# Band attention stepped by query tile with token 0 inside its last group, and the gate and expert parts of the mixture joined

### What does this kernel compute?

```python
def _L1_attn_a_ref(hidden_states, in_w_cls, in_b_cls, out_w_cls, out_b_cls, in_w_loc, in_b_loc, out_w_loc, out_b_loc):
    import jax, jax.numpy as jnp
    import numpy as np
    B, S, E, H, WIN = (2, 256, 128, 16, 16)
    D = E // H
    b, s, e = hidden_states.shape
    sq = s - 1
    scale = 1.0 / np.sqrt(D)
    wq, wk, wv = jnp.split(in_w_cls, 3, axis=0)
    bq, bk, bv = jnp.split(in_b_cls, 3, axis=0)
    q = (hidden_states[:, 0:1] @ wq.T + bq).reshape(b, 1, H, D)
    k = (hidden_states @ wk.T + bk).reshape(b, s, H, D)
    v = (hidden_states @ wv.T + bv).reshape(b, s, H, D)
    scores = jnp.einsum('bqhd,bkhd->bhqk', q * scale, k)
    attn = jax.nn.softmax(scores, axis=-1)
    ctx = jnp.einsum('bhqk,bkhd->bqhd', attn, v).reshape(b, 1, e)
    global_out = ctx @ out_w_cls.T + out_b_cls
    wq, wk, wv = jnp.split(in_w_loc, 3, axis=0)
    bq, bk, bv = jnp.split(in_b_loc, 3, axis=0)
    Q = (hidden_states[:, 1:] @ wq.T + bq).reshape(b, sq, H, D)
    K = (hidden_states @ wk.T + bk).reshape(b, s, H, D)
    V = (hidden_states @ wv.T + bv).reshape(b, s, H, D)
    qpos = jnp.arange(1, s)
    offs = jnp.arange(-WIN, WIN + 1)
    kidx = qpos[:, None] + offs[None, :]
    valid = (kidx >= 1) & (kidx < s)
    kidx_c = jnp.clip(kidx, 0, s - 1)
    Kw = K[:, kidx_c]
    Vw = V[:, kidx_c]
    scores = jnp.einsum('bqhd,bqwhd->bhqw', Q * scale, Kw)
    scores = jnp.where(valid[None, None, :, :], scores, -1e+30)
    attn = jax.nn.softmax(scores, axis=-1)
    ctx = jnp.einsum('bhqw,bqwhd->bqhd', attn, Vw).reshape(b, sq, e)
    local_out = ctx @ out_w_loc.T + out_b_loc
    return jnp.concatenate([global_out, local_out], axis=1)

def _L1_ffn_ref(hidden_states, conf_w, conf_b, gate_w, up_w, down_w, wealth):
    import jax, jax.numpy as jnp
    import numpy as np
    E, K = (8, 2)
    x = hidden_states
    confidences = jax.nn.sigmoid(jnp.einsum('bsh,eh->bse', x, conf_w) + conf_b)
    bids = confidences * wealth
    top_bids, selected_experts = jax.lax.top_k(bids, K)
    sorted_bids = -jnp.sort(-bids, axis=-1)
    payments = jnp.broadcast_to(sorted_bids[..., K:K + 1], top_bids.shape)
    routing_weights = jax.nn.softmax(top_bids, axis=-1)
    combine = jnp.sum(jax.nn.one_hot(selected_experts, E, dtype=x.dtype) * routing_weights[..., None], axis=2)

    def ffn(gw, uw, dw):
        g = jnp.einsum('bsh,ih->bsi', x, gw)
        u = jnp.einsum('bsh,ih->bsi', x, uw)
        return jnp.einsum('bsi,hi->bsh', jax.nn.silu(g) * u, dw)
    expert_out = jax.vmap(ffn)(gate_w, up_w, down_w)
    output = jnp.einsum('ebsh,bse->bsh', expert_out, combine)
    return output

x = L0_attn_a_hidden_states                    # (2, 256, 128)
x = x + _L0_attn_a_ref(_layernorm(x), ...)    # delta rule
x = x + _L0_ffn_ref(_layernorm(x), ...)
x = x + _L0_attn_b_ref(_layernorm(x), ...)    # causal attention
x = x + _L0_ffn_ref(_layernorm(x), ...)
x = x + _L1_attn_a_ref(_layernorm(x), ...)    # band attention and token 0
x = x + _L1_ffn_ref(_layernorm(x), ...)       # mixture
x = x + _L1_attn_b_ref(_layernorm(x), ...)    # window attention
x = x + _L1_ffn_ref(_layernorm(x), ...)       # mixture
return x
```

### What was edited?

Band attention gets functions of its own. A step is now one query tile with all four heads of its group: two score products of two heads (up to 320 columns), two products that add the mask to two heads each, and one reduction over the four. The pairs of the second pass put both heads side by side into one bank, and one mask product serves both. There are 21 steps, and the pairs of a tile follow 5 steps after its scores. The products of zeros between the steps are gone. The products of token 0 stand in steps 16 to 18 and between the closing steps of the last group, and the output products have bank 2.

In the mixture the gate and moe parts are one part, without the meeting of engines between them. The 24 products of zeros are gone. In their place the gate products of the first 12 units (EARLY) run, in three banks in turn; ACT applies Silu to each and keeps it in a new buffer. The transposes of the weights stand ahead of the ninth of them, the row of expert 0 ahead of the eleventh. Units 0 to 11 then have only their up and down products.

```diff
--- before.py
+++ after.py
...
-DELTA_WORDS, WORK_WORDS = 25200, 15200
+DELTA_WORDS, WORK_WORDS = 25200, 15632
...
+EARLY = 12
...
+        sg_early = Arena(work, W.at).take(EARLY, L)
...
-                parts += [(s, "gate"), (s, "moe")]
+                parts += [(s, "moe")]
...
-            "band": dict(pre="lo", bias=True, warm=(256, 256)),
+            "band": dict(pre="lo", bias=True),
...
+        BAND_UNITS, BAND_PAIRS = G * NT, G * NT * 2
+        BAND_STEPS = BAND_UNITS + NT + 1
+
+        def band_pairs(n):
+
+            return [p for p in (2 * (n - NT - 1), 2 * (n - NT - 1) + 1) if 0 <= p < BAND_PAIRS]
+
+        def band_group(n, after):
+
+            g = (n - after) // NT
+            return g if (n - after) % NT == 0 and 0 <= g < G else None
+
+        BAND_ROWS, BAND_SUMS, BAND_SPREAD = NT, 2 * NT + 2, 2 * NT + 3
 
         def run_parts(eng, bodies):
...
+                def scores(n):
+                    g, qt = n // NT, n % NT
+                    if qt == 0:
+                        pe.wait_ge(*due("km_act", 2 * (g + 1)))
+                        pe.wait_ge(*due("km_pool", 2 * (g + 1)))
+                    if n >= 2:
+                        pe.wait_ge(*due("max_done", n - 1))
+                    a, e = band_range(qt)
+                    z = qt * (P + 2 * WIN)
+                    for jp in range(2):
+                        o = banks[:, 2 * (n % 2) + jp, 0:2 * (e - a)]
+                        mm(o, qs[:, g, qt * P:(qt + 1) * P], km[:, g % 3, 2 * jp:2 * jp + 2, a:e], stop=False)
+                        m = mm(o, ident_b[:, :], bc(mask_b["band_qk"][:, z:z + e - a], 1, 2), start=False)
+                    m.then_inc(sig["s1_ready"], 1)
+
...
+                def score_pair(p):
+                    g, kt, jp = p // (2 * NT), p % (2 * NT) // 2, p % 2
+                    if p % (2 * NT) == 0:
+                        pe.wait_ge(*due("qa_ready", g + 1))
+                    if p == 0:
+                        pe.wait_ge(*due("va_ready", 1))
+                    if p >= 2:
+                        pe.wait_ge(*due("p_ready", p - 1))
+                    a, e = band_range(kt)
+                    z, n = kt * (P + 2 * WIN), e - a
+                    o = banks[:, 4 + p % 2, 0:2 * n]
+                    for y in range(2):
+                        mm(o[:, y * n:(y + 1) * n], km[:, g % 3, 2 * jp + y, kt * P:(kt + 1) * P], qa[:, g % 2, a:e],
+                           start=(y == 0), stop=False)
+                    mm(o, ident_b[:, :], bc(mask_b["band_kq"][:, z:z + n], 1, 2), start=False).then_inc(sig["s2_ready"], 1)
+
+                def weigh_values(q):
+                    g, kt = q // NT, q % NT
+                    pe.wait_ge(*due("p_ready", 2 * q + 2))
+                    if kt == 0 and g >= 1:
+                        pe.wait_ge(*due("cs_ready", g))
+                    a, e = band_range(kt)
+                    n = e - a
+                    for j in range(J):
+                        m = mm(cx[32 * j:32 * j + 32, a:e], va[:, kt, J * g + j, :],
+                               pt_band[:, (2 * q + j // 2) % 4, j % 2 * n:(j % 2 + 1) * n],
+                               start=(kt == 0), stop=(kt == NT - 1))
+                    m.then_inc(sig["pv_done"], 1)
+
...
+                def token_query_and_keys():
+                    pe.wait_ge(*due("max_done", BAND_UNITS))
+                    mm(banks[:, 1, 0:1], w["cl_w"][:, 0:P], h[:, 0:1]).then_inc(sig["cl_proj"], 1)
+                    mm(banks[:, 0, :], w["cl_w"][:, P:2 * P], h).then_inc(sig["cl_proj"], 1)
+
+                def token_values():
+                    for t in range(NT):
+                        m = mm(banks[:, 2, t * P:(t + 1) * P], h[:, t * P:(t + 1) * P], w["cl_w"][:, 2 * P:3 * P])
+                    m.then_inc(sig["cl_proj"], 1)
+
+                def token_scores():
+                    pe.wait_ge(*due("cl_step", 2))
+                    pe.wait_ge(*due("cl_evac", 1))
+                    mm(banks[0:H, 3, :], cl_bd, cl_k).then_inc(sig["cl_ps"], 1)
+
+                def token_weights():
+                    pe.wait_ge(*due("cl_step", 7))
+                    for t in range(NT):
+                        m = pe.transpose(banks[:, 0, t * H:(t + 1) * H], cl_p[:, t * P:(t + 1) * P], ident[0:H, 0:H])
+                    m.then_inc(sig["cl_ps"], 1)
+
+                def token_context():
+                    pe.wait_ge(*due("cl_evac", 3))
+                    for t in range(NT):
+                        m = mm(banks[:, 1, 0:H], cl_v[:, t, :], cl_pt[:, t, :], start=(t == 0), stop=(t == NT - 1))
+                    m.then_inc(sig["cl_ps"], 1)
+
+                def token_out():
+                    pe.wait_ge(*due("cl_step", 10))
+                    mm(banks[:, 1, 32:33], w["cl_wo"], cl_c[:, 1:2]).then_inc(sig["cl_ps"], 1)
+
+                for i in range(4):
+                    project(i)
+                fill(FILL_KEYS, six[1])
+                for n in range(BAND_STEPS):
+                    if n < BAND_UNITS:
+                        scores(n)
+                    if n < 4:
+                        project(4 + n)
+                    if n == 4:
+                        project_values()
+                    if band_group(n, BAND_ROWS) is not None:
+                        maxima_to_rows(band_group(n, BAND_ROWS))
+                    for p in band_pairs(n):
+                        score_pair(p)
+                        if p % 2 == 1 and p >= 3:
+                            weigh_values((p - 3) // 2)
+                    if band_group(n, BAND_SUMS) is not None:
+                        sum_weights(band_group(n, BAND_SUMS))
+                    if band_group(n, BAND_SPREAD) is not None:
+                        spread_sums(band_group(n, BAND_SPREAD))
+                    if n == BAND_UNITS:
+                        token_query_and_keys()
+                    if n == BAND_UNITS + 1:
+                        token_values()
+                    if n == BAND_UNITS + 2:
+                        token_scores()
+                weigh_values(BAND_PAIRS // 2 - 1)
+                for g in range(G - 1):
+                    project_out(g)
+                token_weights()
+                sum_weights(G - 1)
+                token_context()
+                spread_sums(G - 1)
+                token_out()
+                project_out(G - 1)
 
...
-            def gate(kind):
-
-                bids(six[5])
-                fill(FILL_GATE, six[4])
-                weights_to_rows(six[5])
-
             def moe(kind):
-
-                expert_row(cx[:, :], 0).then_inc(sig["wbc_ready"], 1)
                 NI = I_MOE // P
                 units = E_FF * NI
+
+                def early_gate(u):
+                    if u >= 3:
+                        pe.wait_ge(*due("silu_ready", u - 2))
+                    mm(six[2 * (u % 3)], w["mo_gate"][:, u * P:(u + 1) * P], h).then_inc(sig["early_ready"], 1)
 
                 def down(u):
                     pe.wait_ge(*due("act_ready", u + 1))
                     mm(mi[:, :], mo_down[:, u * P:(u + 1) * P], act_m[:, u % 3, :], start=(u == 0),
                        stop=(u == units - 1)).then_inc(sig["down_done"], 1)
 
+                bids(six[5])
+                for u in range(EARLY):
+                    if u == EARLY - 4:
+                        weights_to_rows(six[5])
+                    if u == EARLY - 2:
+                        pe.wait_ge(*due("wT_ready", 1))
+                        expert_row(cx[:, :], 0).then_inc(sig["wbc_ready"], 1)
+                    early_gate(u)
+                pe.wait_ge(down_loaded, 16)
                 for u in range(units):
                     e, i = u // NI, u % NI
                     if u >= 2:
                         pe.wait_ge(*due("act_ready", u - 1))
-                    mm(six[2 * (u % 2)], w["mo_gate"][:, u * P:(u + 1) * P], h)
+                    if u >= EARLY:
+                        mm(six[2 * (u % 2)], w["mo_gate"][:, u * P:(u + 1) * P], h)
...
+                def maxima(n):
+                    g, qt = n // NT, n % NT
+                    dve.wait_ge(*due("s1_ready", n + 1))
+                    a, e = band_range(qt)
+                    r = 2 * (n % 2)
+                    heads = banks[:, r:r + 2, 0:2 * (e - a)].rearrange("p b (y k) -> p b y k", y=2)
+                    out = mx[:, g % 2, qt * J:(qt + 1) * J].rearrange("p (b y) -> p b y", b=2)
+                    dve.tensor_reduce(out, heads, AX.X, ALU.max).then_inc(sig["max_done"], 1)
+
...
+                for i in range(4):
+                    split(i)
+                for n in range(BAND_STEPS):
+                    if n < BAND_UNITS:
+                        maxima(n)
+                    if n < 4:
+                        split(4 + n)
+                    if n < BAND_UNITS and n % NT == NT - 1:
+                        split_maxima(n // NT)
+                    if band_group(n, BAND_ROWS) is not None:
+                        add_maxima(band_group(n, BAND_ROWS))
```

(128 more changed lines are left out.)

140 lines of the change are left out of this document (99 added, 41 removed).

### Where does the old version spend its time?

The page is one execution under the profiler, slowest core; times in us unless marked ns, Lnnn a source line. Parts: engine busy times, 40 slices in busy tenths (PEclk is TensorE's granted clock), DMA queues, the critical chain, the costliest instruction groups (busy, mean ns, idle before and its releaser), DMA issues.

```text
span 1019.5 us, 10814 instructions; the slowest of 8 cores (1010.8 to 1019.5 us)
## 1 busy us (share of the span) xinstructions
PE 889.8 (87%) x4192; PEld 497.5 (49%) x4209; DVE 464.8 (46%) x947; ACT 325.9 (32%) x488; POOL 97.1 (10%) x112
## 2 busy tenths in 40 slices
PE   6787888839999889998899797997799989778998
PEld 3587754513454435654445433785344445543443
DVE  1165532355972435651786163552323336833332
ACT  1253102103465304441455412442122235532221
POOL 0075300021000001000100000100100023100000
PEclk9777956658999788997999988998799997999999
DMA  7920000000000000000000002000000000000000
GB/s 194 286 63 1 2 0 1 1 0 0 1 1 1 1 0 1 2 1 1 1 1 1 0 1 82 2 1 1 1 0 1 0 1 1 1 2 0 1 0 10
DMA packets 10551, 16.85 MB, mean 17 GB/s; under 512 B 4034, under 2 KB 7108, under 8 KB 9988
## 3 DMA queue, kind: packets, MB, share of 16 engines
q1 hardware_dynamic: 10500, 16.16, 5.4%
HBM read 15.89 MB, written 0.26 MB: 16 GB/s over the span
## 4 chain that ended last, share of the span: by engine, by line
PE 65%; DVE 13%; issue 5%; ACT 4%; POOL 1%; POOLq 0%; ACTq 0%; DVEq 0%; PEldq 0%
PE banks L628 63%; DVE work L1442 4%; ACT work L1806 2%; ACT L1806 1%; PE banks L733 1%; POOL work L2125 1%; DVE hT L1322 0%; DVE delta L1698 0%; ACT sq L1806 0%; POOLq L591 0%; DVE ident_b L1781 0%; ACT km L1806 0%; PE banks L904 0%; DVE work L1577 0%; DVE qa L1459 0%
## 5 line engine op out<-in xcount | busy, mean ns | idle before, releaser
L1806 ACT ACTIVATE work<-banks 128x512 f32<-128x512 f32 (+8 forms) x266 | 177.7, 679 | 306.4 <-PE banks L628 299.4
L628 PE MATMUL banks<-work,weights 128*128 128x512 f32 (+3 forms) x440 | 220.9, 623 | 7.2 <-DVE work L1577 2.3
L1442 DVE TENSOR_REDUCE work<-banks 128x1 f32<-128x512 f32 (+5 forms) x256 | 132.3, 544 | 49.4 <-PE banks L628 48.0
L628 PE MATMUL banks<-delta 128*128 128x128 f32 (+7 forms) x700 | 121.4, 358 | 23.3 <-DVE delta L1670 7.9
L628 PEld LDWEIGHTS banks<-work,weights 128*128 128x128 f32 (+2 forms) x440 | 82.7, 197 | 109.7 <-issue 93.2
L628 PEld LDWEIGHTS banks<-delta 128*128 128x128 f32 (+2 forms) x700 | 91.8, 223 | 50.1 <-issue 29.9
L628 PE MATMUL banks<-km,qs 128*128 128x512 f32 (+5 forms) x256 | 100.9, 417 | 7.2 <-DVE work L1442 2.7
L1636 DVE TENSOR_TENSOR work<-work,banks 128x512 f32<-128x512 f32 x64 | 43.9, 687 | 122.2 <-ACT work L1806 122.2
L628 PE MATMUL banks<-zeros_b 128*128 128x512 bf16 (+2 forms) x360 | 89.1, 340 | 1.7 <-issue 1.0
L628 PE MATMUL banks<-hT,weights 128*128 128x512 f32 x156 | 85.8, 642 | 1.7 <-PEq L591 1.0
L628 PE MATMUL banks<-qa,km 128*128 128x512 f32 (+5 forms) x256 | 73.2, 372 | 0.6 <-DVE qa L1459 0.2
(11 more groups left out here) (240 smaller groups left out, 868.0 us busy)
## 6 DMA issues: line engine op xcount, KB each, us to landing
weights<-in_mo_gate SPq DMA_DIRECT2D x1, 2048.0 KB
weights<-in_mo_up SPq DMA_DIRECT2D x1, 2048.0 KB
weights<-in_mo_down SPq DMA_DIRECT2D x1, 2048.0 KB, 8.6
weights<-in_ff_w SPq DMA_DIRECT2D x1, 1024.0 KB
delta<-in_de_taps SPq DMA_DIRECT2D x1, 768.0 KB, 6.0
delta<-in_levels SPq DMA_DIRECT2D x1, 320.0 KB, 5.7
delta<-in_band_qk SPq DMA_DIRECT2D x1, 320.0 KB
delta<-in_band_kq SPq DMA_DIRECT2D x1, 320.0 KB
```

The lines of the kernel that those rows point to most:

```text
L628: return pe.matmul(o, lhsT, rhs, start=start, stop=stop, skip_group_check=True)
L1442: dve.tensor_reduce(mx[:, g % 2, n:n + 1], s1[:, i % 2, 0:e - a], AX.X, ALU.max)\
L1806: return act.activation(o, i, fn, **k)
```

### How fast was the old version?

| what | before |
|---|---|
| measured time, median of 3 (us) | 1019.91 (1019.79 to 1020.66) |
| the profiled execution's own time (us) | 1021.32 |
| span of the slowest core, core 4 (us) | 1019.5 |
| PE busy (us, share) | 889.8 (87%) |
| PEld busy (us, share) | 497.5 (49%) |
| DVE busy (us, share) | 464.8 (46%) |
| ACT busy (us, share) | 325.9 (32%) |
| POOL busy (us, share) | 97.1 (10%) |
| mean granted clock of TensorE, core 4 | 0.879 |
| PE share of the chain that ended last | 65% |
| ACT table load, mean of 30 (ns) | 1283 |

### What was predicted before the run?

TensorE was taken to bound band attention and the mixture units, only passing time in the gate part. From 1019.9 us, 17 us for both mixtures and 15.5 us for band attention gave 987 us, range 973 to 1001 us (8 in 10).

### Faster or slower?

Faster: a run takes 3.0% less time than it did.

The changed kernel takes 990.04 us (median of 4 runs, 988.25 to 992.21), against 1020.28 us for the kernel before in the same series. The ratio is 0.9704, with a 95% interval from 0.9683 to 0.9725.

A forecast was written before the change was run, and what follows sets the result against it.

The forecast's parts named there:

- Gate products moved into the wait for the gate: Mixtures: twelve gate products, 11.3 us, leave the bound stretch for 8.3 us of zeros and idle; 8.5 us off each mixture.
- Two more table loads on ACT, one of them ahead of the weights: Mixture: Silu falls between two uses of the gate's function on ACT, costing about two more table loads of 1.283 us.
- The loop of band attention: Band attention: no zeros and double-width score and mask products take 7 us off; first exponential still waits for the projections.
- Token 0 spread over the last group: Band attention: token 0 ran alone for 11.6 us; about 3 us of TensorE work stays, so 8.5 us go.
- The zeros were credited as overlapped work that could go: Band attention: the 82 products of zeros go, credited with 19.3 us that overlaps other work; part of the loop's 7 us.
- Half clock in the loop: Band loop without zeros falls to 0.50, some 25 us more; mixtures give nothing: about 1024 us; slower by over 0.2%: 0.03.

### Why was the prediction right, and where its steps were off?

The forecast was 987 us, the time is 990.04 us. The main causes are two, shown by runs that separate them. The first is the gate products of twelve units in each mixture, moved into the wait for the gate: with this part of the change alone the kernel took 1002.5 us, 16.6 us less than before, and with only these products taken out of the wait again (parts still joined) both mixtures were back at 109.9 and 109.4 us, 19 us more than in the changed kernel. The second is band attention in steps of one tile with token 0 inside, 15.5 us in its stage, of which token 0 gives 5 us; the whole change takes 12.5 us less than the mixture part alone.

That the sum came within 3 us is in part luck. The terms of the forecast add up to 32.5 us (1019.9 to 987.4 us). On the slowest cores the three stages in question gave 35.6 us, 1.6 us came ahead of them, and window attention took 5.7 us back, which the forecast did not have, so that the spans differ by 31.5 us. Two terms inside band attention were off in opposite directions.

- **Gate products moved into the wait for the gate: 8.5 us for each mixture forecast, 9.8 and 8.9 us measured.** Right in its mechanism, with both of its sizes high. It had 11.3 us leave for twelve products, from 0.47 us for a matmul, and took 3 us off, which is 8.3 and not 8.5 us. The 1.88 us for four matmuls hold the tail of the last, of about 0.6 us; the four start 0.43 us apart, so a product takes 0.86 us and twelve of them 10.3 us. On the slowest cores the first up product of the first mixture starts 21.65 us behind the norm's square, where it was 20.43 us, and from it to the next norm's square it is 78.66 instead of 89.69 us: 11.0 less 1.2 us are the 9.8 us. Eleven gate products at 0.86 us are 9.4 us of these 11.0 us. The rest is half clock that fell away: two matmuls of the first unit ran in 1.9 us, and now four run in 1.88 us. Joining the parts did nothing that shows: joined, but with the zeros, the mixtures took 109.9 and 109.4 us.
- **Two more table loads on ACT, one of them ahead of the weights: wrong.** The page of the profile counts 30 loads before and after. The load for Silu only came earlier, and the Tanh behind it ran without one. The gate was late by 1.3 us for another reason: its Tanh, ready to start at 714.6 us, stands behind seven Silus in ACT's program and ran at 716.2 us. The Trainium skill (ScalarE: Activation LUTs, section Table sets: the hidden batching unit) says that tables are loaded as named sets, so what counts is a change of set and not of function; the trace agrees, with no load between Silu and Tanh.
- **The loop of band attention, 7 us, its first exponential unmoved because it waits for the projections: the size was low and the reason wrong.** The first exponential came 5 us earlier (25.2 instead of 30.2 us behind the norm's square). It had waited for the pass of maxima of the first group, whose last ten of 16 units stood behind the projection of the values, at 0.84 us for every two heads. The four heads of a tile now go at once, and the pass ends 5.1 us earlier, beside that projection. Up to 1.6 us of the 5 us can be the missing zeros, by the kernel in which only they were taken out. With token 0 kept out of the loop, the two stretches up to the last exponential were 24.75 and 33.58 us against 30.19 and 38.10 us: 10.0 us by the medians, 9.4 us on cores that met the same clock at the start of the stage.
- **Token 0 spread over the last group, 8.5 us: too high, and it made up for the low term above.** The stretch behind the last exponential did shrink from 22.2 to 13.25 us. But the loop grew by 3.0 us for its products, and the closing chain still waits. With token 0 put back behind the loop, band attention was 5.0 us longer on cores that met the same clock at its start (3.6 us by the medians). The forecast took all 11.6 us of the chain as gone and subtracted 3 us; 8.0 us went, less the 3.0. In the kernel's time none of it shows: with token 0 put back it took 989.5 us.
- **The zeros were credited as overlapped work that could go.** That is true only together with the tiles. With nothing changed but the zeros gone, the clock stood at 0.50 from 646 to 676 us and the kernel took 1027.2 us, 8 us more than before. In the loop of tiles the clock held 1.00 at 9.1 us busy of 10, and there zeros are not free: 55 of them put back made the loop 4.3 us longer. At full clock a group of the loop (four heads on four tiles) took 11.19 us before, 10.74 us with the zeros gone and nothing else, and 10.0 us in tiles without zeros: of the 1.2 us a group, the zeros are 0.45 us.
- **Half clock in the loop, named as the strongest way to slower, was real with the steps of one head, but priced too high.** The forecast had some 25 us more and a kernel of 1024 us, though its own terms add up to 1029 us (1019.9 - 15.5 + 25). With the zeros alone gone and 20 to 34 us at 0.50, band attention took 4.5 us more in the median and 9.3 us on the core with the longest half clock. In the changed kernel the clock fell only for some 3 us around the end of the projections, on seven of eight cores, and again behind the loop.
- **Not forecast: window attention, unchanged, took 3.2 us longer (median of the cores), 5.7 us on the slowest.** The median lies between two groups, four cores at 82.6 us and four at 87.0 to 87.3 us, where it was 80.3 to 82.2 us. The windows of one core of each group show it, near the end of that stage.

```profile
core 0: us, PE busy (x) PEld busy (x) DVE busy (x) ACT busy (x) POOL busy (x), PEclk, DMA share, GB/s
...
871.00:876.00 5.00, 5.00 (x55) 2.75 (x50) 0.00 (x0) 1.70 (x4) 0.00 (x0) 0.94 0.02 3
```

```profile
core 1: us, PE busy (x) PEld busy (x) DVE busy (x) ACT busy (x) POOL busy (x), PEclk, DMA share, GB/s
...
875.00:880.00 5.00, 5.00 (x23) 2.08 (x21) 0.00 (x0) 1.20 (x2) 0.00 (x0) 0.50 0.02 3
880.00:885.00 5.00, 5.00 (x24) 2.54 (x24) 0.83 (x2) 0.22 (x1) 0.00 (x0) 0.58 0.00 0
```

The same code met 0.50 on one core and 0.94 on the other. Why a core's clock falls there in one run and not in another was not settled, nor whether the changed kernel makes the fall more likely.

### What carries over to other kernels?

Where an engine only passes the time, put work there that bounds a later stretch: 24 matmuls moved into the wait for the gate gave 9 to 10 us a time, while taking the barrier away gave nothing that shows. A hand-over between two engines costs its round trip per step, so widen the step (here four heads instead of one) before you look at the columns. Once the step is wide the columns count: 55 products of zeros then cost 4.3 us in the loop. Before products of zeros are taken out, look at the granted clock without them: taken out alone they cost 8 us here. And a gain in one stage has to be checked in the stages behind it.

### What was not expected of the hardware?

Three kernels whose band attention takes 75.1, 76.2 and 78.7 us take 990.0, 991.0 and 989.5 us in all. The differences come back in stages with unchanged code, where the granted clock falls or does not: window attention took between 81.0 and 84.8 us in the seven traces (medians), and the 19 to 21 matmuls ahead of a norm 5.79 us at 1.00 or 8.22 us at 0.56. So a few microseconds in one stage can't be read from the kernel's time alone. With units of one head and no zeros the clock fell to 0.50 for 20 to 34 us, with tiles of four heads and no zeros it held 1.00 to the last exponential, after some 3 us at 0.50 around the end of the projections on seven of eight cores. The Trainium skill (TensorE: Matmul & The Clock Gate, section Loop structure matters more than you think) says: "Whether your matmuls stay warm is determined by **your loop nest**". The two loops agree. Window attention in the changed kernel does not: with one and the same code the clock fell for longer on four cores than on the other four.
